# A two-layer graph network with a message-passing block: node rows are multiplied by the layer matrices before they are gathered, and the radial network moves to the second layer

## The edit

The rows of a node are now multiplied by both matrices of the layer before they go into the table. In the norm stage TensorE turns each tile and multiplies it by W0 (into the gathered table) and by lw0 (into a new table hl0, with the bias). In layer 0 the normalised rows of the next layer are turned and multiplied by W1 and lw1 in the same way. A window of a layer then is the sum of its gathered rows and its own row (two f16 matmuls by the identity), scaled and added to the row of hl. The three radial products and their Silu move from layer 0 to layer 1. The scale of the f16 tables now comes from the largest column norm of W0 and W1, which costs two ScalarE squares and eight matmuls ahead of the degrees.

```diff
--- before.py
+++ after.py
...
+        hl_d = [dram("hl0_d", (NPAD, D)), dram("hl1_d", (NPAD, D))]
...
+                    sp.wait_ge(n_hl, j * 2 + 1 + b)
+                    sp.dma_start(hl_d[0][bass.ds((j * 2 + b) * P, P), :], hl_out[b][:, :]).then_inc(hl_st[b], 16)
...
             load_x(0)
-            with sp.Fori(0, NW // 2 - 1) as j:
-                load_x(j + 1)
+            load_x(1)
+            with sp.Fori(0, NW // 2 - 2) as j:
+                load_x(j + 2)
                 store_table(j)
...
-                def self_rows(w, S=S, L=L):
-                    after(sp, S["self_done"], w)
+                def load_self(w, S=S, L=L):
+                    after(sp, S["self_used"], w)
                     sp.dma_start(tw[:, :], rows(tab_d[L], w)).then_inc(S["self_in"], 16)
+
+                def load_hl(w, S=S, L=L):
+                    after(sp, S["y_read"], w)
+                    sp.dma_start(hlw[:, :], rows(hl_d[L], w)).then_inc(S["hl_in"], 16)
...
                 def store_tab(w, S=S):
-                    sp.wait_ge(S["tout"], w + 1)
+                    sp.wait_ge(S["tab_ready"], w + 1)
                     sp.dma_start(rows(tab_d[1], w), tout[:, 0, :]).then_inc(S["tab_stored"], 16)
+
+                def store_hl(w, S=S):
+                    sp.wait_ge(S["hl_ready"], w + 1)
+                    sp.dma_start(rows(hl_d[1], w), agg[:, :]).then_inc(S["hl_stored"], 16)
...
                 if L == 0:
-                    peeled(sp, [(0, load_ef), (0, self_rows), (4, store_hid), (3, store_r), (3, store_tab)])
+                    peeled(sp, [(0, load_self), (0, load_hl), (1, store_r), (2, store_tab), (2, store_hl)])
                     sp.wait_ge(S["r_stored"], 16 * NW)
                     sp.wait_ge(S["tab_stored"], 16 * NW)
+                    sp.wait_ge(S["hl_stored"], 16 * NW)
                 else:
-                    peeled(sp, [(0, self_rows), (2, load_r0), (5, store_x1), (4, load_x), (7, store_up)])
+                    peeled(sp, [(0, load_ef), (0, load_self), (3, store_up), (0, load_hl), (4, store_hid), (0, load_r0),
+                                (1, load_x), (2, store_x1)])
...
@@ -457,10 +486,12 @@
             def norm_tiles(j, bs):
                 for b in bs:
                     g_.wait_ge(n_t, j * 2 + 1 + b)
-                    g_.tensor_tensor(tn[:, b, :], tn[:, b, :], bia["g0"][:, :], ALU.mult).then_inc(n_g, 1)
+                    g_.tensor_tensor(tn[:, b, :], tn[:, b, :], bia["g0"][:, :], ALU.mult)
+                g_.drain()
                 for b in bs:
-                    g_.wait_ge(n_hi, j * 2 + 1 + b)
-                    g_.tensor_tensor(tout[:, b, D:], t32[:, b, :], tout[:, b, 0:D], ALU.subtract).then_inc(n_out, 1)
+                    if not isinstance(j, int) or j > 0:
+                        g_.wait_ge(n_tr, j * 2 - 1 + b)
+                    g_.tensor_tensor(t32[:, b, :], tn[:, b, :], bia["be0"][:, :], ALU.add).then_inc(n_g, 1)
 
...
+            ac.wait_ge(s_big, 16 * len(W))
+            for L, k in enumerate(("W0", "W1")):
+                if L > 0:
+                    ac.wait_ge(sq_sum, L)
+                ac.activation(wsq[:, :, :], W[k][:, :, :], ACT.Square).then_inc(sq_ready, 1)
+            ac.wait_ge(nrm_max, 1)
+            ac.activation(bound[:, :, 7], bound[:, :, 7], ACT.Sqrt).then_inc(nrm_root, 1)
...
                     ac.wait_ge(n_rs2, base + 1 + b)
+                    if not isinstance(j, int) or j > 0:
+                        ac.wait_ge(n_g, base - 1 + b)
                     ac.activation(tn[:, b, :], hrel[:, b, :], ACT.Identity, bias=mv[:, b, 4:5],
                                   scale=mv[:, b, 3:4]).then_inc(n_t, 1)
+
+            def table_tiles(base, j, bs):
                 for b in bs:
-                    ac.wait_ge(n_t32, base + 1 + b)
+                    ac.wait_ge(n_tr, base + 1 + b)
+                    if not isinstance(j, int) or j > 0:
+                        ac.wait_ge(n_mm, base - 1 + b)
+                    ac.copy(AT[:, b * 4:b * 4 + 4, :],
+                            bank[b][:, :].rearrange("p (c n) -> p c n", c=4)).then_inc(n_ht, 1)
+                for b in bs:
+                    ac.wait_ge(n_mm, base + 1 + b)
                     after(ac, t_st[b], j, 16)
-                    ac.copy(tout[:, b, 0:D], t32[:, b, :]).then_inc(n_hi, 1)
-
-            looped(ac, lambda j: norm_tiles(j * 2, j, (0, 1)), NW // 2)
+                    ac.mul(tout[:, b, 0:D], bank[2 + b][:, :], col(dup[:, 0, :], base + b)).then_inc(n_hi, 1)
+
+            norm_tiles(0, 0, (0, 1))
+            norm_tiles(2, 1, (0, 1))
+            table_tiles(0, 0, (0, 1))
+            with ac.Fori(2, NW // 2) as j:
+                norm_tiles(j * 2, j, (0, 1))
+                table_tiles(j * 2 - 2, j - 1, (0, 1))
             norm_tiles(NW - 1, NW // 2, (0,))
+            table_tiles(NW - 3, NW // 2 - 1, (0, 1))
+            table_tiles(NW - 1, NW // 2, (0,))
...
-
-                def self_high(w, S=S, L=L):
-
-                    ac.wait_ge(S["self_in"], (w + 1) * 16)
-                    after(ac, S["self_done"], w)
-                    ac.mul(hw0[:, :], tw[:, 0:D], col(rse[:, L, :], w)).then_inc(S["self_high"], 1)
-
-                def aggregate(w, S=S, L=L):
-
-                    ac.wait_ge(S["sum_done"], w + 1)
-                    after(ac, S["turned"], w)
-                    ac.mul(agg[:, :], bank[0][:, :], col(dse[:, L, :], w)).then_inc(S["agg_ready"], 1)
-
-                def copy_at(w, S=S):
-                    ac.wait_ge(S["turned"], w + 1)
-                    after(ac, S["dense_done"], w)
-                    ac.copy(AT[:, 0:4, :], bank[1][:, :].rearrange("p (c n) -> p c n", c=4)).then_inc(S["at_a"], 1)
...
                 def scaled(w, S=S):
 
                     ac.wait_ge(S["scale"], w + 1)
+                    after(ac, S["h1_ready"], w)
                     ac.activation(tn[:, 0, :], r[:, :], ACT.Identity, bias=mv[:, 0, 4:5],
                                   scale=mv[:, 0, 3:4]).then_inc(S["tn"], 1)
 
+                def copy_at(w, S=S):
+                    ac.wait_ge(S["turned"], w + 1)
+                    after(ac, S["dense_done"], w)
+                    ac.copy(AT[:, 0:4, :], bank[1][:, :].rearrange("p (c n) -> p c n", c=4)).then_inc(S["at_ready"], 1)
+
                 def high(w, S=S):
-                    ac.wait_ge(S["t32"], w + 1)
+                    ac.wait_ge(S["dense_done"], w + 1)
                     after(ac, S["tab_stored"], w, 16)
-                    ac.copy(tout[:, 0, 0:D], t32[:, 0, :]).then_inc(S["high"], 1)
+                    ac.mul(tout[:, 0, 0:D], bank[2][:, :], col(dup[:, 1, :], w)).then_inc(S["high"], 1)
...
                 if L == 0:
-                    peeled(ac, [(1, act1), (1, self_high), (2, copy_at), (3, relu_r), (3, std), (3, scaled), (3, high),
-                                (0, aggregate), (2, act2), (3, act3), (4, lambda w: None)])
+                    peeled(ac, [(1, relu_r), (2, high), (1, std), (1, scaled), (1, copy_at)])
                 else:
-                    peeled(ac, [(1, self_high), (2, copy_at), (4, copy_xT), (6, copy_hT), (7, up_out), (3, relu_r), (5, std),
-                                (5, relu_h), (0, aggregate)])
+                    peeled(ac, [(1, act1), (1, relu_r), (2, act2), (2, std), (2, relu_h), (1, copy_xT), (3, act3),
+                                (2, copy_hT), (2, up_out), (4, lambda w: None)])
...
+
+            def table_tiles(base, j, bs):
                 for b in bs:
-
-                    ve.wait_ge(n_g, base + 1 + b)
-                    if not isinstance(j, int) or j > 0:
-                        ve.wait_ge(n_out, base - 1 + b)
-                    ve.scalar_tensor_tensor(out=t32[:, b, :], in0=bia["be0"][:, :], scalar=col(dup[:, 0, :], base + b),
-                                            in1=tn[:, b, :], op0=ALU.mult, op1=ALU.add).then_inc(n_t32, 1)
-
-            looped(ve, lambda j: norm_tiles(j * 2, j, (0, 1)), NW // 2)
+                    ve.wait_ge(n_hi, base + 1 + b)
+                    ve.scalar_tensor_tensor(out=tout[:, b, D:], in0=bank[2 + b][:, :], scalar=col(dup[:, 0, :], base + b),
+                                            in1=tout[:, b, 0:D], op0=ALU.mult, op1=ALU.subtract).then_inc(n_out, 1)
+                    after(ve, hl_st[b], j, 16)
+                    ve.tensor_tensor(hl_out[b][:, :], bank[4 + b][:, :], bia["b0"][:, :], ALU.add).then_inc(n_hl, 1)
+
+            norm_tiles(0, 0, (0, 1))
+            norm_tiles(2, 1, (0, 1))
+            table_tiles(0, 0, (0, 1))
+            with ve.Fori(2, NW // 2) as j:
+                norm_tiles(j * 2, j, (0, 1))
...
-                                            op0=ALU.mult, op1=ALU.add)
-                    ve.drain()
-                    ve.wait_ge(S["agg_ready"], w + 1)
-                    ve.scalar_tensor_tensor(out=agg[:, :], in0=hw[:, :], scalar=col(dinv2, w), in1=agg[:, :],
```

(177 more changed lines are left out.)

69 lines of the change are left out of this document (22 added, 47 removed).

## The program it belongs to

```python
N = 6250; D = 512; E = 100000         # src random, dst = 6250 * u**2, edges sorted by dst
h = relu(layernorm(x))
# GCN block: every node also has a self loop; norm = dinv[row] * dinv[col]
h = layer_norm(h) * g0 + be0
h = segment_sum(norm * (h @ W0)[row], col) + b0 + h @ lw0.T + lb0
h = relu(h);  x_final = h
h = layer_norm(h) * g1 + be1
h = segment_sum(norm * (h @ W1)[row], col) + b1 + h @ lw1.T + lb1
x_final = x_final + relu(h)
x = x + x_final @ pw.T + pb
# message passing block
h = relu(layernorm(x));  x0, x1 = linear(h)                # W_up0, W_up1
w1..w4 = split(radial(edge_attr_8))                        # three 64-wide silu layers, then W_mlp4
messages from w*, x0[src], x1[src], edge_attr_4, summed over dst
return x + linear(sums) / 10                               # W_out0, W_out1
```

## Baseline

| what | value |
|---|---|
| time, median of 3 runs (lowest to highest) | 5978.75 us (5975.02 to 5998.94) |
| profiled execution: its own time, span | 5940.53 us, 5938.5 us |
| mean granted TensorE clock | 0.938 |
| busy TensorE (PE), its weight loads (PEld) | 4762.2 us (80%), 2248.8 us (38%) |
| busy VectorE (DVE), ScalarE (ACT), GpSimd (POOL) | 3104.0 us (52%), 2429.2 us (41%), 2754.8 us (46%) |
| software queue of the gathers | 641.89 MB, 37.2% of 16 engines' span |

### One profiled run, no edit

One profiled execution on the slowest core, in us unless ns is written; L12 is line 12 of the kernel. 1 busy time (PEld: TensorE's weight loads), 2 busy tenths in 40 slices (PEclk: granted clock), 3 DMA queues, 4 the chain that ended last, 5 costly groups with the idle time before them and its releaser, 6 DMA issues.

```text
span 5938.5 us, 105272 instructions
## 1 busy us (share of the span) xinstructions
PE 4762.2 (80%) x17270; PEld 2248.8 (38%) x17415; DVE 3104.0 (52%) x8522; ACT 2429.2 (41%) x6372; POOL 2754.8 (46%) x3491
## 2 busy tenths in 40 slices
PE   2104677889999656788999989999999999999988
PEld 1001223334444212344555544444444444444444
DVE  7861122334444211233444457777777777767776
ACT  0350012334444200111222256666666666666655
POOL 0246666555544466656554334444443333333332
PEclk9997788889999867889999999999999999999999
DMA  2125666566555566656665534444444434333433
GB/s 80 55 104 155 177 183 191 174 187 192 185 183 178 146 178 182 185 181 195 210 202 190 165 113 119 115 115 116 118 120 116 117 112 119 114 115 112 117 115 97
DMA packets 405451, 865.45 MB, mean 146 GB/s; under 512 B 59957, under 2 KB 167733, under 8 KB 405286
## 3 DMA queue, kind: packets, MB, share of 16 engines
q0 software_dynamic: 195840, 641.89, 37.2%
q1 hardware_dynamic: 209574, 223.17, 11.7%
HBM read 762.10 MB, written 102.72 MB: 146 GB/s over the span
## 4 chain that ended last, share of the span: by engine, by line
PE 38%; issue 21%; DVE 11%; ACT 8%; DVEq 6%; ACTq 5%; POOL 5%; POOLq 2%; another core or an unknown queue 1%; DMA 1%; SPq 0%; PEldq 0%
PE bank L1146 12%; PE bank L1181 10%; POOL ring L518 4%; PE bank L1278 3%; PE bank L1196 3%; ACT dense_w L721 3%; DVEq L1031 3%; ACT hB L710 3%; ACTq L707 2%; DVE hA L1039 2%; PE bank L1230 2%; DVEq L1041 2%; PE bank L1223 2%; DVE hA L1025 2%; PE bank L1173 1%
## 5 line engine op out<-in xcount | busy, mean ns | idle before, releaser
L518 POOL DMA_INDIRECT ring<-tab_d,idx x1568 | 1566.1, 999 | 1095.7 <-PE bank L1146 579.7
L1146 PE MATMUL bank<-ring,ohp 128*128 x3904 | 1082.8, 438 | 763.3 <-POOLq L530 567.8
L1278 PE MATMUL bank<-dense_w,oh 128*128 128x512 f32 x3520 | 1619.9, 603 | 65.6 <-DVE dense_w L1048 64.4
L484 POOL DMA_INDIRECT ring<-up_d,idx x880 | 879.0, 999 | 497.1 <-POOL idx L480 348.4
L721 ACT ACTIVATE dense_w<-hA,hC 128x128 f32<-128x128 f32 x2640 | 819.6, 388 | 657.1 <-DVE hA L1039 600.2
L1278 PEld LDWEIGHTS bank<-dense_w,oh 128*128 128x128 f32 x3520 | 633.1, 190 | 858.0 <-issue 669.3
L1146 PEld LDWEIGHTS bank<-ring,ohp 128*128 x3904 | 420.9, 108 | 1388.1 <-issue 1068.4
L929 DVE TENSOR_TENSOR ohp<-iota_w,dst_f 128x512 f32 x392 | 267.7, 692 | 1049.6 <-PE bank L1146 658.7
L1181 PE MATMUL bank<-dense_w,AT 128*128 128x512 f32 x1568 | 690.0, 593 | 0.0
L480 POOL COPY idx<-src_i 128x2 int32 x440 | 80.6, 183 | 1064.8 <-DVE dense_w L1048 977.0
L1268 PE MATMUL bank<-w,hC 64*128 64x256 f32 x3520 | 506.4, 406 | 31.1 <-issue 20.1
(11 more groups left out here) (165 smaller groups left out, 4358.9 us busy)
## 6 DMA issues: line engine op xcount, KB each, us to landing
hC<-hid_d SPq DMA_DIRECT2D x440, 64.0 KB
tab_d<-tout SPq DMA_DIRECT2D x98, 256.0 KB, 2.0
tw<-tab_d SPq DMA_DIRECT2D x98, 256.0 KB
ring<-tab_d,idx POOLq DMA_INDIRECT x1568
hid_d<-hC SPq DMA_DIRECT2D x98, 256.0 KB
ring<-up_d,idx POOLq DMA_INDIRECT x880
r_d<-r SPq DMA_DIRECT2D x49, 256.0 KB
r0w<-r_d SPq DMA_DIRECT2D x49, 256.0 KB
```

The lines of the kernel that those rows point to most:

```text
L484: g_.indirect_dma_start(ring_v[:, b, k, :], None, table, bass.IndirectOffsetOnAxis(idx_t[:, b, k:k + 1], 0)).then_inc(S["got"][b], 16)
L518: g_.indirect_dma_start(ring_h[:, b, k, :], None, table, bass.IndirectOffsetOnAxis(idx_b[:, b, k:k + 1], 0)).then_inc(S["got"][b], 16)
L1146: ins = pe.matmul(bank[0][:, :], ohp_b[:, bass.ds(at, 1), k, :].rearrange("p b n -> p (b n)"), ring_b[:, bass.ds(slot, 1), k, h, :].rearra ...
L1278: ins = pe.matmul(bank[h][:, :], oh[:, b, k, :], msg[:, b, k, h, :], start=False, stop=False, skip_group_check=True)
```

## Forecast, written ahead of the run

The prediction took the norm stage to be bound by projection plus normalisation in sequence, and layer 0 by gathers early and TensorE late. Its sum was 5979 + 400 - 235 - 20 = 6124 us; forecast 6120 us, range 6010 to 6210.

## On the chip

The kernel now needs 7.5% more time.

The changed kernel takes 6429.91 us (median, 6416.56 to 6438.4) against 5975.25 us (5969.52 to 5998.94) for the kernel before: a ratio of 1.0754, 95% interval 1.0738 to 1.077. It is 455 us slower. The forecast was 6120 us, range 6010 to 6210. The profiled execution of the changed kernel has a span of 6427.6 us, 489 us more than that of before.

What follows compares the result with a forecast made beforehand.

Steps and rivals of the forecast that it cites:

- The norm stage: Norm stage: projection and normalisation add up instead of overlapping, 26.5 us per pair, 650 us instead of 255, +395 us.
- The clock: Norm stage: TensorE idles some 9 us per pair, then starts at a granted 0.50, adding 2.5 to 3 us.
- Layer 0: Layer 0: loses three radial products, half the turning and two table loads per window; 1,285 us instead of 1,520, -235 us.
- The floor of 1,150 us: Layer 0: some 1,030 GpSimd gather instructions keep the layer from going under about 1,150 us.
- Layer 1: Layer 1: loses 6.87 + 0.9 us per window, gains 5.8 us of radial products with table loads; -20 us.
- The message block: Message block: untouched by the change, forecast difference 0 us.

## Looking back

### Why the prediction was wrong

The measured cause. The changed kernel takes 6429.91 us instead of 5975.25. By the spans of the profiled executions (489 us longer), the norm stage grew by 376 us and layer 1 by 321 us, while layer 0 fell by 198 us. Most of both growths comes from ScalarE, VectorE and the load queue, which work in program order and stood waiting for TensorE with other work behind. Three changes of order alone, with the same arithmetic, took the kernel to 5961.48 us, 0.998 times the one before. Evicting the products of the norm stage one round later took 231 us from that stage. Moving ScalarE's second Silu behind the scaled Relu and loading the window's own row ahead of the edge features took 295 us from layer 1, when these two were changed alone; with all three it was 234 and 251 us. What is left is a draw: the two layers take 125 us less than before the change, the stages ahead of them 142 us more.

- **The norm stage: right, and for the right reason.** The prediction said that projection and normalisation add up to 26.5 us per pair, because ScalarE and VectorE wait for the products before they normalise again, +395 us. A pair took 26.2 us, the stage with the preparation +376 us. With evictions one round later a pair took 15.35 us. So of the 376 us, 231 were order (the idle time and the slow start of the products behind it), and some 124 of the other 145 are the pace of TensorE's added products, 15.35 us a pair instead of 10.3.
- **The clock: right.** The prediction added 2.5 to 3 us for products that start at half clock behind an idle time. A first projection after 8.55 us of idling took 6.44 us, most of it at a granted 0.50, against 3.43 us at 1.00; one pair earlier it took 5.31 us, so the term is 1.9 to 3.0 us.
- **Layer 0: right in sign, 37 us too good.** Expected -235, measured -198 us. Late windows fell from 18.9 to 15.0 us as forecast, so the 37 us lie in the earlier ones. The floor of 1,150 us that the prediction set by the gathers is 1,180 us by its own row (1,030 instructions at 131 in 150 us); the forecast of 1,285 lay above both. With the radial network put back, layer 0 took 1584 us, 261 more; so its removal gave 261 us, and the rest of the change, as ordered in that run, cost layer 0 about 63 us against the 1521 us of the kernel before.
- **Layer 1: the step that failed.** The prediction set the removed products (6.87 + 0.9 us a window) against the radial ones (5.8 us), a gain of 2 us a window or 97 us in 49, counted 20 of them without working out why, and so got -20 us; measured were +321 us. It added up TensorE's work and did not follow ScalarE's and the sync queue's new order. The second Silu waited for the buffer that the third radial product frees behind the edge sum, and the square root, whose input was ready, and the scaled Relu stood behind it: TensorE waited 248 us for them in 48 windows, against 6.5 us before. In 15 of these windows the Silu started later still than that product explains, by some 45 us in all as I estimate, and the cause of this part is open; with the order changed the wait for the scaled Relu was 1.6 us all the same. And the own row, which the edge sum now needs first, was loaded behind edge features that wait for the first radial product, nearly TensorE's last step of a window: 98 us in 49 windows. Late windows took 26.5 us in the mean, where those of before took 19.2; with both orders mended they took 20.9, and the quickest 16.6 us. Put back into layer 0, the radial network left layer 1 at 1298 us, 493 less: moving it saved 261 us in one layer and cost 493 in the other.
- **The message block: right**, 2471 and 2461 us.

The prediction had used the right rule on the norm stage (write down each engine's order and see which wait stands ahead of ready work) and left it out in the layer where it took the change to be nearly neutral. The two removed waits of layer 1 are not worth their listed length: removing the 248 us for the scaled Relu alone gave 132 us, because the waits for the own row and for turned tiles grew; removing 91 of the 98 us for the own row alone gave 134 us, since the wait for the scaled Relu fell by 31 us and TensorE's busy time by 28 us with it.

The Trainium skill says under "Engine vs sequencer instructions" of "PSUM — Partial Sum Buffer" that the queues of ScalarE, VectorE and GpSimd are strictly first in, first out. By that rule the square root could not pass the waiting Silu, and the trace agrees: in one late window ScalarE idled 8.06 us ahead of the Silu, and for the last 4.9 us of them the statistics for the square root were ready (3632.48 to 3637.41).

What stays open: why the three alterations together gave 44 us less in layer 1 than the two that concern it, what delayed ScalarE's second Silu in the 15 windows, and how much of the 63 us that layer 0 lost lies in its shorter lags; no run varied them.

### What to carry to other kernels

When work moves between stages, write the order of every in-order engine and DMA queue in the new stage and mark each wait: whatever stands behind a wait for the slow engine becomes as late as that engine, even if it was ready. Place work that waits for this round's products last, and work whose inputs are ready first; load what the next round needs first ahead of what it needs last. Filling an idle engine with work is free only if the stage's other engines don't have to stop for the result in the same round.

### What the runs showed of the hardware

A table load of ScalarE took 1.28 us between Silu and the square root. It started 0.02 us after the Silu's end, and the square root 0.01 us after its own (3639.55 + 1.28, 3640.84), so a switch cost no more than the load itself here. Four matmuls of 128x512 in f32 took 5.31 to 6.44 us after 8.55 us of idling, 4.31 us behind 4.49 us of idling and a turning of 1.12 us, and 3.43 us when TensorE had been busy. And a listed wait was no measure of its worth: taking away the 98 us of waiting for a load gave 134 us, taking away the 248 us for an activation gave 132 us.
